# Evictions shared out between VectorE and ScalarE in a two-block perceiver kernel: another pattern, and a reordered start of the stage

## What was changed

Of the units 0 to 29, `on_vector` gave chunk 0 to VectorE in every second unit (15 of 30); it now does in two of three (20 of 30), and the last two units stay as they were. The small exponential on `spare` (the first Exp after the Gelu stage) comes after `columns(3, 0)` in ScalarE's list, not before it. In TensorE's list `value_rows(2)` and `query_columns(0)` now come ahead of `queries(1)`, and the numbering of the step semaphore follows that order.

```diff
 def on_vector(u, c):
 
-    return (u % 2 == 0 or u >= LAST - 1) if c == 0 else ((u == LAST - 1 and c < TURNED) or (u == LAST and c < 3))
+    return (u % 3 < 2 or u >= LAST - 1) if c == 0 else ((u == LAST - 1 and c < TURNED) or (u == LAST and c < 3))
...
-        (QLAT, WABS, MLAT, LAST_TAPS, DLAT, DLIN0, DLIN1, DBC, B_ROWS, Q_PS0, Q_PS1, Q_TR0, Q_TR1, ON_TR0, ON_TR1, VALUE0_MADE, Q_MADE,
+        (QLAT, WABS, MLAT, LAST_TAPS, DLAT, DLIN0, DLIN1, DBC, B_ROWS, Q_PS0, Q_TR0, Q_PS1, Q_TR1, ON_TR0, ON_TR1, VALUE0_MADE, Q_MADE,
...
+            columns(3, 0)
             act.activation(spare[:, :], spare[:, :], ACT.Exp)
-            columns(3, 0)
...
             queries(0)
             value_rows(1)
             columns(3, 1)
+            value_rows(2)
+            query_columns(0)
             queries(1)
-            query_columns(0)
-            value_rows(2)
```

## The program it belongs to

```python
q = _fq_sym(q, axis=-1)                 # queries, keys and values rounded to 8 bits
k = _fq_sym(k, axis=-1)
v = _fq_sym(v, axis=2)
attn = jnp.einsum('bhqd,bhkd->bhqk', q, k)
attn = jax.nn.softmax(attn.astype(jnp.float32), axis=-1)
attn = _fq_unsigned(attn, axis=-1)      # probabilities rounded to 0..255
out = jnp.einsum('bhqk,bhkd->bqhd', attn, v)   # then out @ Wp + bp
```

## Baseline

| what | value |
|---|---|
| median of 3 runs | 439.59 us |
| the profiled execution's own time | 440.83 us |
| its span in the profile | 438.8 us |
| busy: PE, DVE, ACT, POOL | 409.4, 354.1, 305.4, 105.9 us |
| chain of waits, by engine | PE 45%, DVE 42%, issue 5%, ACT 5% |
| chain, line L1387 (`maxima`) | 21% + 10% of the span |
| L1387, 128x1024 f32 | x88 + x40, 1298 ns each |
| L1002, 128x4096 | x21 + x10, 3716 ns each |
| L1017, 128x512 f32 | x75, 593 ns each |

### One profiled run, no edit

One profiled execution on the slowest core, in us unless ns is written; L12 is line 12 of the kernel. 1 busy time (PEld: TensorE's weight loads), 2 busy tenths in 40 slices (PEclk: granted clock), 3 DMA queues, 4 the chain that ended last, 5 costly groups with the idle time before them and its releaser, 6 DMA issues.

```text
span 438.8 us, 9425 instructions
## 1 busy us (share of the span) xinstructions
PE 409.4 (93%) x3862; PEld 298.2 (68%) x3862; DVE 354.1 (81%) x577; ACT 305.4 (70%) x387; POOL 105.9 (24%) x177
## 2 busy tenths in 40 slices
PE   8889899999999999999779999999999999888897
PEld 4778778856556664577447767777777777856686
DVE  2846762789999999987999999999999999544343
ACT  3246834688888777453889999999999999711110
POOL 3100402134444444001245333411111211010000
PEclk9999999999999999999999999999999999679899
DMA  7898931501100000369489989898999993100000
GB/s 274 301 424 288 125 162 52 214 15 47 26 24 25 28 11 0 109 257 442 211 241 252 273 265 268 256 259 223 286 276 232 265 267 62 25 1 0 1 0 24
DMA packets 48244, 71.45 MB, mean 163 GB/s; under 512 B 38954, under 2 KB 41674, under 8 KB 42698
## 3 DMA queue, kind: packets, MB, share of 16 engines
q1 hardware_dynamic: 47626, 67.32, 51.6%
q0 software_dynamic: 576, 3.54, 2.2%
HBM read 61.58 MB, written 1.15 MB: 143 GB/s over the span
## 4 chain that ended last, share of the span: by engine, by line
PE 45%; DVE 42%; issue 5%; ACT 5%; DMA 2%; SPq 1%; DVEq 0%; ACTq 0%
DVE arena L1387 21%; DVE w L1387 10%; PE ps L1671 6%; PE ps L1781 5%; PE ps L1680 5%; PE ps L2058 4%; DVE arena L1398 2%; PE ps L1564 2%; DMA arena<-in_segg 2%; PE ps L1628 2%; PE ps L1720 2%; PE ps L2069 2%; PE ps L1921 1%; PE ps L1493 1%; PE ps L1588 1%
## 5 line engine op out<-in xcount | busy, mean ns | idle before, releaser
L1387 DVE CUSTOM_DVE_ANT_0 arena<-ps,arena 128x1024 f32<-128x1024 f32 x88 | 108.0, 1298 | 0.0
L1897 PE MATMUL ps<-arena 128*128 128x512 bf16 x256 | 76.5, 380 | 7.6 <-DVE arena L1387 4.3
L1002 ACT ACTIVATE arena<-arena 128x4096 uint8<-128x4096 f32 x21 | 78.0, 3716 | 4.2 <-POOL arena L697 4.1
L1921 PEld LDWEIGHTS ps<-cst,arena 128*128 128x128 f32 x384 | 47.8, 144 | 24.9 <-ACT arena L1002 10.1
L1921 PE MATMUL ps<-cst,arena 128*128 128x128 f32 x384 | 60.2, 282 | 3.5 <-ACT arena L1017 3.5
L1941 PE MATMUL ps<-vrow,arena 128*128 128x16 f16 x841 | 55.1, 170 | 0.5 <-ACT w L1017 0.5
L1941 PEld LDWEIGHTS ps<-vrow,arena 128*128 128x128 f16 x841 | 51.3, 96 | 3.9 <-ACT w L1017 0.6
L1387 DVE CUSTOM_DVE_ANT_0 w<-ps,arena 128x1024 f32<-128x1024 f32 x40 | 49.6, 1298 | 0.0
L1944 PE MATMUL ps<-vrow,arena 128*128 128x16 f16 x768 | 46.8, 170 | 0.0
L1944 PEld LDWEIGHTS ps<-vrow,arena 128*128 128x128 f16 x768 | 41.7, 98 | 1.4 <-DVE arena L1398 0.3
L672 POOL TENSOR_TENSOR arena<-arena 128x1024 f32<-128x1024 f32 x14 | 33.0, 2360 | 39.2 <-DVE arena L1276 39.2
(11 more groups left out here) (278 smaller groups left out, 746.9 us busy)
## 6 DMA issues: line engine op xcount, KB each, us to landing
arena<-ks_scr SPq DMA_DIRECT2D x32, 1024.0 KB, 5.3
arena<-in_w SPq DMA_DIRECT2D x1, 4488.0 KB, 20.9
arena<-in_columns SPq DMA_DIRECT2D x4, 1024.0 KB, 9.0
arena<-in_w0b SPq DMA_DIRECT2D x1, 2560.0 KB, 18.7
w<-in_w SPq DMA_DIRECT2D x1, 2286.0 KB, 12.0
arena<-in_w SPq DMA_DIRECT2D x1, 2048.0 KB, 7.7
arena<-in_fill SPq DMA_DIRECT2D x1, 2048.0 KB, 8.2
arena<-bc_scr SPq DMA_DIRECT2D x14, 128.0 KB, 3.1
```

What stands on the lines that cost most here:

```text
L1002: act.activation(out8[:, :, 0], s_sb[u % 3], ACT.Exp, bias=nb[:, u % 3:u % 3 + 1], accum_out=zall[:, u:u + 1]).then_inc(p_ready, 1)
L1387: dve.tensor_tensor_reduce(s_sb[slot][:, keys], ps[:, 2 * (c % 2):2 * (c % 2) + 2, :].rearrange("p a n -> p (a n)"), ksb[h % 2][:, keys], ...
L1897: mm = pe.matmul(bank(2 * (c % 2) + m, 0, 512), qz[h // 8][:, h % 8, b * L:(b + 1) * L], kT[:, h // 8, k:k + 512], start=True, stop=True)
L1921: mm = pe.transpose(bank(4 + n % 3, k * P, P), words[:, w:w + P], ident)
```

## Forecast, written ahead of the run

The prediction took VectorE to bound the cross attention's unit loop. From 439.6 us it added 3.0 for five evictions and 1.2 for later queries, giving 443.8 us, 8 times in 10 between 441.0 and 446.0.

## Measured

The kernel now needs 0.64% more time.

| | before | after |
|---|---|---|
| median of 20 runs each | 437.3 us (435.22 to 440.83) | 440.16 us (438.89 to 444.48) |
| ratio | | 1.0064, 95% interval 1.0035 to 1.0094 |
| profiled execution: own time, span | 440.83, 438.8 us | 442.38, 440.6 us |
| mean granted TensorE clock in it | 0.980 | 0.984 |

The change costs 437.3 x 0.0064 = 2.8 us (1.5 to 4.1). The single runs of one kernel spread over more than that, and their time goes with the TensorE clock that was granted: the changed kernel took 439.3 us (median of 10 runs) with a mean clock of 0.995 or more, and 443.5 us (6 runs) at 0.99 or less; of 34 further runs of the kernel before, 15 with the high clock took 435.6 us and 15 with the low one 440.0. At a like clock the difference is 3.7 us high and 3.6 us low. One more run of the kernel before, 442.08 us, counts as slow and stands in none of these groups.

A forecast was written before the change was run, and what follows sets the result against it.

The forecast's parts named there:

- VectorE paces the loop: In the cross attention's unit loop, VectorE's gapless list sets the pace; five more evictions cost 5 x 0.60 = 3.0 us.
- What ScalarE and TensorE are spared buys nothing: In the unit loop, five evictions off ScalarE and 40 correcting matmuls off TensorE gain nothing; both engines wait for VectorE.
- The later queries of the second block: Ahead of the loop, queries(1) starts only after the first block's transpose, moving the first maxima by 1.2 us.
- The hidden table load: Ahead of the loop, the 1.28 us load behind columns(3, 0) delays value_rows(0) and the second columns; nothing more counted.
- 439.6 + 3.0 + 1.2 = 443.8: Whole kernel: 439.6 us start, plus 3.0 for loop evictions and 1.2 for later queries, gives 443.8 us.
- The rival: In the loop, ScalarE or TensorE paces: 2.4 us back, 1.2 us lost at the start, 438.4 us; no separate chance given.

## Afterwards

### Why the prediction was wrong on the time, and right on the mechanism

**VectorE paces the loop: right, and the main cause.** The prediction said that five more evictions of 0.60 us on a VectorE list without gaps cost 3.0 us. The time from the first maxima instruction to the last grew from 162.0 to 165.3 us, and with the sharing alone changed to 165.2; that kernel took 438.98 us against 437.02, a ratio of 1.0049 (1.0005 to 1.0093). VectorE was busy for 60.00 of 60 us in the middle of the loop, before and with the sharing alone changed. This is the main cause of the slowdown: 3.0 us of evictions added to the engine that the others wait for, and some 0.2 us of late starts with them. An eviction costs the list 0.60 us for 1024 float16 values and a maxima instruction 1.20 us for 1024 float32 values. The Trainium skill's page "VectorE: DVE Perf Modes" (section "The perf-mode tier table (the rule you actually need)") allows a tensor_scalar from PSUM up to twice the plain rate; the trace is in line with that, at 0.59 ns a value for the eviction against 1.18 for the maxima instruction, which is another operation; no run here shows the eviction at the plain rate.

**What ScalarE and TensorE are spared buys nothing: right.** The prediction took the five evictions off ScalarE and the 40 matmuls off TensorE as worth nothing. ScalarE's waits for the next unit's bias grew from 6.1 to 11.4 us, TensorE's ahead of its scores from 7.6 to 11.0, and with the sharing alone changed they were 2.3 and 1.4 us less busy in 60 us while the loop went slower. ScalarE's eviction is shown as 0.59 us long, but three of them and the step to the next unit take 1.43 us (303.64 to 305.07 in the trace before), so 0.48 us each. The Trainium skill's page "ScalarE: Activation LUTs" (section "What ACT_TABLE_LOAD costs") says that ACTIVATEs in a row overlap by some 93 ns; the trace shows about 110.

**The later queries of the second block: right, and slightly over-sized.** The prediction had the first maxima 1.2 us later. With TensorE's order at the start alone changed, and in the full change, it was 1.05 us. The prediction let the second queries' matmuls start when the transpose ahead of them had ended; they started 0.12 us behind its start (209.45 against 209.33), and it lasts 0.29. With the order alone the time was 437.95 against 437.02 us, an interval (0.9985 to 1.006) that fits 1.05 us and doesn't prove it.

**The hidden table load: right by the traces.** The prediction counted nothing for it. It moved from an idle stretch to just behind columns(3, 0), where ScalarE's idle time before those columns grew from 4.58 to 6.10 us and the load ran at 206.03. The value rows behind it started at 207.43 and the second columns at 208.34, and VectorE's wait for the second queries still ended with TensorE's matmuls for them (L1850). The load wasn't moved alone, but the kernel with TensorE's order alone changed left it in its old place, and from the first L1850 to the first maxima both took 6.57 us. The load takes 1.28 us, as the Trainium skill's page "ScalarE: Activation LUTs" has it (section "What ACT_TABLE_LOAD costs"); the page adds a drain of some 1.38 us to a switch, but here the exponential began at 207.32, 0.01 us behind the load, so the measurement decides: 1.3 us in all.

**The step that failed: the level that the sum "439.6 + 3.0 + 1.2 = 443.8" starts from.** 439.59 us was the median of three runs that lay between 437.0 and 440.83. Twenty runs gave 437.3 us, and from there the same terms give 441.5. The measured 440.16 us lies 1.3 us under that, and 0.84 us under the range of 441.0 to 446.0. The prediction names no doubt about the level, though its three runs lay 3.8 us apart; with 437.3 in the sum, 441.5 would have stood in the same range.

**The 1.3 us that are left are in the main of the size of the clock's share.** At a like granted clock the difference was 3.7 us (439.3 against 435.6, clock 0.995 or more) and 3.6 us (443.5 against 440.0, 0.99 or less); at the median it was 2.8. Of the runs of the kernel before, 15 of 34 had the low clock, of the changed kernel 6 of 21, so the middle run of each is a different mix. The traces have 1.05 + 3.3 = 4.3 us, so 0.6 to 0.7 us are missing at a like clock too: 0.2 of them lie outside the profiled span (a run's own time is 2.03 us over its span before and 1.80 after, on average), the rest stays open. Where the clock bites can be read from the traces: from the first filler matmul behind the loop (L1493, which only keeps TensorE busy) to the end took 49.0 us in each of the four altered kernels of the experiments (mean clocks 0.992 to 1.0), 52.1 in the trace before (0.980), 50.75 in the one after (0.984). Between the two traces that alone hides 1.4 us of the change. Whether the change itself makes the low clock rarer, or 21 and 34 draws fell so, stays open.

**The rival.** Had ScalarE or TensorE paced the loop, 438.4 us was forecast for the change. Taking five evictions off VectorE instead of adding them made the loop 0.6 us shorter, not slower; ScalarE then came up to 59.09 us of 60 and VectorE began to have gaps. ScalarE is the next limit, 0.3 us in two units behind, but it was not the limit. Another reading is that the pattern costs and not the number. With as many evictions as before, but in neighbouring pairs of units, the loop did take 1.8 us more (163.8 against 162.0), though the time was 437.18 us against 437.02. Its late starts stand where two units that ScalarE evicts are neighbours. The changed kernel has no such neighbours, and its late starts come to 0.2 us, so the pattern explains none of its 3.0.

### What to carry to other kernels

When two engines share a job, ask which one has no gaps in that stretch, and price the move by the distance of starts on that engine's timeline, not by the instruction's shown length; the busy share of the other engine is worth nothing until the first has gaps. Two engines within 0.3 us of each other per two units are balanced already: a step one way gained little here (0.35%, and the interval has room for nothing) and the other way cost the whole step. Where the heavy units of the second engine stand counts too: side by side they cost 1.8 us of the loop here, with the sum of each list as it was. A forecast in absolute microseconds also needs the level of the kernel before, and three runs that spread by 0.9% don't give it to better than that spread.

### What the runs showed of the hardware that was not expected

The same program at the same work ran 435.3 to 441.4 us, and the time went with the granted TensorE clock: 435.6 us at a mean of 0.995 or more, 440.0 us at 0.99 or less. The clock dropped to 1.2 GHz in the loop's drain and in the short dependent steps behind it, in some executions and not in others, with the same gap in TensorE's work ahead of it (busy for 0.73 of 2 us). A fall didn't cost time everywhere: in the changed kernel's trace the granted clock was 0.83 from 220 to 230 us as well, and VectorE, which sets the pace there, stayed busy for 10.00 of these 10 us. The Trainium skill's page "TensorE: Matmul & The Clock Gate" (Part 1, "The HAM clock gate") says that the number of slow matmuls at a kernel's start varies from run to run, and puts the price of that ramp under 1% of a typical span. The falls here came late in the kernel and not at its start, and the difference between the two groups of runs is 4.3 us, 1.0%, more than the change itself.
